# A depthwise stage whose vertical pooling reads fp32 values, and whose remaining operand is split with its four column phases laid apart

## The diff under test

The matrix `vpool` becomes fp32, and the mix multiplies it with `o_in` as loaded, in fp32: one product in place of two in fp16. The split of `o_in` (`o_hi` on ScalarE, `o_lo` on VectorE) is gone. `r_sum` has the padded width of 104, and its split covers all of it, zero margins included (1664 elements of a row in place of 1552). `r_hi` and `r_lo` are written with the column phases apart, so that the moving operand of each `flip` matmul is one contiguous run; the splits read `r_sum` with a step of 4 elements. The row loads wait for the mix in place of the split.

```diff
-        vpool = tile(top, "vpool", [H, P], F16)
+        vpool = tile(top, "vpool", [H, P], F32)
...
-            o_hi = tile(ctx, "o_hi", [H, CB, WQ], F16)
-            o_lo = tile(ctx, "o_lo", [H, CB, WQ], F16)
-            r_sum = tile(ctx, "r_sum", [H, CB, W + 1], F32)
-            r_hi = tile(ctx, "r_hi", [H, CB, WQ], F16)
-            r_lo = tile(ctx, "r_lo", [H, CB, WQ], F16)
+            r_sum = tile(ctx, "r_sum", [H, CB, WQ], F32)
+            r_hi = tile(ctx, "r_hi", [H, PH, CB, WG], F16)
+            r_lo = tile(ctx, "r_lo", [H, PH, CB, WG], F16)
...
+            def phases(part):
+
+                return part[:].rearrange("p k (g f) -> p f k g", f=PH)
...
-                        sp.wait_ge(c_olo, n - DEEP + 1)
+                        sp.wait_ge(c_m, CG * (n - DEEP + 1))
...
-                    pe.wait_ge(c_olo, n + 1)
+                    pe.wait_ge(c_mir, n + 1)
                     pe.wait_ge(c_rlo, n + 1)
-                    terms = ((vpool, o_hi), (vpool, o_lo), (flip, r_hi), (flip, r_lo))
                     for r in range(H // BR):
                         if past(n):
                             pe.wait_ge(c_mlo, CG * n - CG + r + 1)
-                        for k, (place, rows_) in enumerate(terms):
+                        for ph in range(PH):
+                            out = ps_m[r][ph * Q:(ph + 1) * Q, 0:MN].rearrange("p (k g) -> p k g", g=WG)
+                            src = ap(o_in[j], CB * WQ, 0, H, ph, [[WQ, CB], [PH, WG]])
+                            pe.matmul(out, vpool[:, r * Q:(r + 1) * Q], src, start=True, stop=False)
+                        for part in (r_hi, r_lo):
                             for ph in range(PH):
-                                out = ps_m[r][ph * Q:(ph + 1) * Q, 0:MN].rearrange("p (k g) -> p k g", g=WG)
-                                src = ap(rows_, CB * WQ, 0, H, ph, [[WQ, CB], [PH, WG]])
-                                mm = pe.matmul(out, place[:, r * Q:(r + 1) * Q], src, start=(k == 0), stop=(k == 3))
+                                mm = pe.matmul(ps_m[r][ph * Q:(ph + 1) * Q, 0:MN], flip[:, r * Q:(r + 1) * Q],
+                                               part[:, ph].rearrange("p k g -> p (k g)"), start=False, stop=part is r_lo)
                         mm.then_inc(c_m, 1)
...
                 def split_in(t, j, n):
-                    act.wait_ge(c_mir, n + 1)
                     if past(n):
                         act.wait_ge(c_m, CG * n)
-                    act.activation(o_hi[:], o_in[j][:], ACT.Copy).then_inc(c_ohi, 1)
                     act.wait_ge(c_rm, n + 1)
-                    act.activation(r_hi[:, :, PADL:PADL + W + 1], r_sum[:], ACT.Copy).then_inc(c_rhi, 1)
+                    act.activation(r_hi[:], phases(r_sum), ACT.Copy).then_inc(c_rhi, 1)
...
                 def split_in(t, j, n):
-                    dve.wait_ge(c_ohi, n + 1)
-                    dve.tensor_tensor(o_lo[:], o_in[j][:], o_hi[:], ALU.subtract).then_inc(c_olo, 1)
                     dve.wait_ge(c_rhi, n + 1)
-                    dve.tensor_tensor(r_lo[:, :, PADL:PADL + W + 1], r_sum[:], r_hi[:, :, PADL:PADL + W + 1],
-                                      ALU.subtract).then_inc(c_rlo, 1)
+                    dve.tensor_tensor(r_lo[:], phases(r_sum), r_hi[:], ALU.subtract).then_inc(c_rlo, 1)
...
-    c["vpool_d"] = (pooled * inside / WS).astype(np.float16)
+    c["vpool_d"] = (pooled * inside / WS).astype(np.float32)
```

More of the change, by code:

```diff
@@ L1072, in build @@
             c_edge = sem("edges_zeroed")
-            EDGES = 2 * (4 + 2)
+            EDGES = 2 * (4 + 1)
             c_mir = sem("mirrored_column_written")
-            c_ohi = sem("values_hi_split")
-            c_olo = sem("values_lo_split")
             c_sum2 = sem("row_pairs_summed")
@@ L1157, in _ @@
             def _(pool):
-                for part in (*o_in, r_hi, r_lo):
+                for part in (*o_in, r_sum):
                     pool.memset(part[:, :, 0:PADL], 0.0).then_inc(c_edge, 1)
@@ L1285, in rest @@
                     dve.wait_ge(c_sum8, n + 1)
-                    dve.scalar_tensor_tensor(out=r_sum[:, :, 0:W], in0=sum8[:], scalar=1.0 / WS, in1=l_in[j][:],
+                    dve.scalar_tensor_tensor(out=r_sum[:, :, PADL:PADL + W], in0=sum8[:], scalar=1.0 / WS, in1=l_in[j][:],
                                              op0=ALU.mult, op1=ALU.add).then_inc(c_r, 1)
                     dve.wait_ge(c_r, n + 1)
-                    dve.tensor_copy(r_sum[:, :, W:W + 1], r_sum[:, :, W - 2:W - 1]).then_inc(c_rm, 1)
+                    dve.tensor_copy(r_sum[:, :, PADL + W:PADL + W + 1],
+                                    r_sum[:, :, PADL + W - 2:PADL + W - 1]).then_inc(c_rm, 1)
                 def split_in(t, j, n):
-                    dve.wait_ge(c_ohi, n + 1)
-                    dve.tensor_tensor(o_lo[:], o_in[j][:], o_hi[:], ALU.subtract).then_inc(c_olo, 1)
                     dve.wait_ge(c_rhi, n + 1)
-                    dve.tensor_tensor(r_lo[:, :, PADL:PADL + W + 1], r_sum[:], r_hi[:, :, PADL:PADL + W + 1],
-                                      ALU.subtract).then_inc(c_rlo, 1)
+                    dve.tensor_tensor(r_lo[:], phases(r_sum), r_hi[:], ALU.subtract).then_inc(c_rlo, 1)
                 def split_taps(t, j, n):
```

## What the kernel has to compute

```python
ax = _avgpool(jnp.pad(out, ((0, 0), (0, 0), (0, 1), (0, 0)), mode='reflect'), ws, 1, ws // 2 - 1, 0)
ay = _avgpool(jnp.pad(out, ((0, 0), (0, 0), (0, 0), (0, 1)), mode='reflect'), 1, ws, 0, ws // 2 - 1)
out = ax + ay + local
out = jnp.pad(out, ((0, 0), (0, 0), (0, 1), (0, 1)), mode='reflect')
out = _conv(out, w_dw, (ws - 1) // 2, groups=C)
```

## The kernel as it stood

| what | value |
|---|---|
| median of 3 runs (lowest to highest) | 3082.02 us (3072.18 to 3084.09) |
| profiled execution, its own time | 3082.23 us |
| its span in the trace | 3080.4 us |
| TensorE busy, whole span | 2592.0 us (84%) |
| VectorE busy, whole span | 2351.8 us (76%) |
| between 2120 and 2460 us (depthwise stage, 340 us): TensorE busy | 308.49 us |
| the same stretch: VectorE busy | 320.09 us |
| the same stretch: ScalarE busy | 195.74 us |
| the same stretch: GpSimd busy | 95.55 us |
| the same stretch: granted TensorE clock, share of full | 0.99 |

### Profiler output for the unedited kernel

The page is one execution under the profiler, slowest core; times in us unless marked ns, Lnnn a source line. Parts: engine busy times, 40 slices in busy tenths (PEclk is TensorE's granted clock), DMA queues, the critical chain, the costliest instruction groups (busy, mean ns, idle before and its releaser), DMA issues. The chain is left out here.

```text
span 3080.4 us, 75296 instructions
## 1 busy us (share of the span) xinstructions
PE 2592.0 (84%) x25687; PEld 1342.1 (44%) x25687; DVE 2351.8 (76%) x4486; ACT 1874.3 (61%) x3692; POOL 930.5 (30%) x880
## 2 busy tenths in 40 slices
PE   1049888888888898888898888885999994999999
PEld 1014444444444444444444444442444451555555
DVE  5748888888888888888888888887999975556551
ACT  4527777777777777777777777774555554334331
POOL 2004444434444444444444444442222223000000
PEclk9989999999999999999999999997999995999999
DMA  6833333333333333333333333337677646333411
GB/s 230 300 101 77 81 80 80 80 80 80 80 80 80 80 80 80 80 80 80 80 78 76 77 79 80 79 80 170 175 178 183 174 119 199 85 126 90 149 43 47
DMA packets 255605, 329.30 MB, mean 107 GB/s; under 512 B 170112, under 2 KB 221952, under 8 KB 254400
## 3 DMA queue, kind: packets, MB, share of 16 engines
q1 hardware_dynamic: 250480, 323.98, 40.7%
q10 hardware_dynamic: 4560, 2.48, 0.4%
q0 software_dynamic: 384, 1.00, 0.1%
HBM read 140.88 MB, written 100.59 MB: 78 GB/s over the span
## 5 line engine op out<-in xcount | busy, mean ns | idle before, releaser
L902 POOL TENSOR_TENSOR p_lo<-p,p_hi 128x512 f16<-128x512 f32 x576 | 673.3, 1169 | 1128.5 <-ACT p_hi L841 1119.7
L960 DVE TENSOR_SCALAR qblk<-q_st,mask 128x384 f16<-128x384 f16 x1164 | 490.2, 481 | 3.1
L968 DVE TENSOR_REDUCE mx<-ps 128x8 f32<-128x512 f32 x582 | 390.9, 685 | 94.3 <-PE ps L690 85.3
L840 ACT ACTIVATE p<-ps 128x512 f32<-128x512 f32 x576 | 342.8, 595 | 159.4 <-PE ps L715 151.9
L709 PE MATMUL ps<-qblk,k_hi 128*64 128x512 f16 x1152 | 233.7, 402 | 149.7 <-DMA qblk<-qblk 124.3
L841 ACT ACTIVATE p_hi<-ps 128x512 f16<-128x512 f32 x576 | 341.1, 592 | 18.1 <-issue 18.1
L633 PE MATMUL ps_l<-slab_lo,wl_hi 128*128 128x384 f16 x882 | 294.3, 334 | 0.0
L634 PE MATMUL ps_l<-slab_hi,wl_lo 128*128 128x384 f16 x882 | 294.2, 334 | 0.0
L632 PE MATMUL ps_l<-slab_hi,wl_hi 128*128 128x384 f16 x882 | 294.2, 334 | 0.0
L1462 PE MATMUL ps_c<-z_hi,w_hi 128*128 128x384 f16 (+1 forms) x864 | 283.2, 328 | 11.6 <-DVE z_lo L1654 11.6
L1464 PE MATMUL ps_c<-z_hi,w_lo 128*128 128x384 f16 (+1 forms) x864 | 282.8, 327 | 0.0
(11 more groups left out here) (182 smaller groups left out, 6382.1 us busy)
## 6 DMA issues: line engine op xcount, KB each, us to landing
qblk<-qblk SPq DMA_DIRECT2D x194, 384.0 KB, 4.7
xb<-in_x SPq DMA_DIRECT2D x4, 4608.0 KB, 15.6
local_d<-loc SPq DMA_DIRECT2D x48, 384.0 KB, 4.2
attn_d<-o_t SPq DMA_DIRECT2D x48, 384.0 KB, 6.1
o_in<-attn_d SPq DMA_DIRECT2D x128, 144.0 KB, 3.7
l_in<-local_d SPq DMA_DIRECT2D x128, 144.0 KB, 3.7
taps<-in_bands SPq DMA_DIRECT2D x32, 576.0 KB, 5.0
dw_d<-d_out SPq DMA_DIRECT2D x32, 576.0 KB, 4.2
```

The lines of the kernel that those rows point to most:

```text
L840: act.activation(p32[w % SLOTS][:], ps_2[w % 2][:], ACT.Exp)
L902: pool.tensor_tensor(p_lo[w % SLOTS][:], p32[w % SLOTS][:], p_hi[w % SLOTS][:], ALU.subtract).then_inc(s_plo, 1)
L960: last = dve.tensor_scalar(qblk[s % 2][hh][:, h], src, mask[:, h:h + 1], None, ALU.mult)
L968: dve.tensor_reduce(mx[:, w * HALF:(w + 1) * HALF], ps_1[w % 2][:].rearrange("p (h j) -> p h j", h=HALF), AX.X, ALU.max).then_inc(s_max, 1)
```

## Measured

The kernel now needs 4.5% more time.

The kernel after the change takes 3218.97 us (median of 4 runs, 3212.94 to 3222.34) against 3079.11 us before: a ratio of 1.0454, 95% interval 1.0425 to 1.0483. It is 4.5% slower, about 140 us, and outside the range of the prediction.

The account below looks back on a forecast made before the run. The depthwise loop through r_sum, r_hi, r_lo, row sums and GpSimd's sum was taken to bound it: 5.55 plus 7.86 us, about 13.4 us a chunk, some 3 us more over 31 chunks; 3086 us, range 3074 to 3126.

Parts of the forecast that it names:

- the 1.88 us of `o_lo` taken from VectorE: Depthwise stage, 32 chunks: looks like 60 us saved, but expected not to show, as VectorE then idles waiting for r_hi.
- 1.61 us of r_hi (1.50 scaled by 1664/1552), 1.89 us of r_lo, scaled alike: Depthwise chunk: expected times of the ScalarE and VectorE splits of r_sum, scaled from the kernel before by element count.
- the sum: Start of r_sum to end of r_lo: 2.00, 1.61, 1.89 and some 0.05 us hand-over, 5.55 us against 5.44 before.
- the fp32 set, four products of 416 columns side by side, taken at 0.74 us: Mix on TensorE: at full clock, as much as the two fp16 sets it replaces, so the mix gets no longer.
- the arc up to `r_sum`: End of r_lo through row sums and GpSimd's 3.84 us to next r_sum: 7.86 us, expected untouched.
- The way to a slower end that was named: Mix: fp32 sets cost 1.47 us, mix about 1.5 us longer, m_lo 1.2 us late, 3124 us; slower overall had 0.29.
- Its side remark, a lower clock after longer gaps of TensorE: Mix: a lower clock in TensorE's longer gaps would act like the dearer fp32 sets; no size of its own.
- the phases laid apart would pass faster: TensorE: fp16 matmuls, 0.38 us for four of 416 columns before, should pass faster with phases apart; no size given.
- the longer arc around `r_hi` (0.1 us): Depthwise loop: r_sum to r_lo grows from 5.44 to 5.55 us, so the period becomes about 13.4 us, 0.1 us more.

## Looking back

### Why the prediction was wrong

The main cause of the loss is the step with which the new code reads. To lay the four column phases apart, the splits read every fourth fp32 element of `r_sum`, and the fp32 products read every fourth of `o_in`: each element comes from 16 bytes of its own. ScalarE's split of 1664 elements took 3202 ns after, and 1593 ns in a run that differed only in reading neighbours; VectorE's took 3126 and 1887 ns. An fp32 set of four products took 1.45 us with the step and 0.70 us without it, both at the full granted clock. With neighbours read in both places the kernel took 3089.82 us, 1.0033 times the kernel before, against 3218.97 us with the steps.

The Trainium skill, "Advanced Engine Details and Errata", section "SBUF Cachelines", says that SBUF has lines of 16 bytes, that an access on a new line each time is penalised, and that at least two hits on a line hide the latency. For fp32 the runs here agree: against neighbours, one element for each 16 bytes doubled the cost on TensorE and about doubled it on ScalarE (VectorE 1.66 times), and with two elements for each 16 bytes the kernel took 3089.99 us. The runs changed the step of fp32 reads alone, so they do not tell a step of 16 bytes from a step of four elements.

Point by point:

- That the 1.88 us of `o_lo` taken from VectorE would not show, because the wait for `r_hi` takes their place, was right. With neighbours read by the splits and by the fp32 products, VectorE stood idle 1.67 us in front of each `r_lo`, and the kernel was 0.3% slower than before, not faster.
- The step that failed was "1.61 us of r_hi (1.50 scaled by 1664/1552), 1.89 us of r_lo, scaled alike", the sizes of the two splits. It scaled a duration by the element count alone. The two terms measured 3.20 and 3.13 us, and both lie on the path, one after the other: 1.59 + 1.24 = 2.83 us above the sum, where a chunk took 4.32 us more in all (17.64 us against 13.32 us). Undoing the step in the splits alone gave 3117.48 us, so it was worth 101 us.
- The second size that was off was the fp32 set, four products of 416 columns side by side, taken at 0.74 us. That figure came from fp32 products of 128 columns in the preparation, 0.45 us each, halved because their clock was taken to be low. The trace of the kernel before grants them 1.00 (49.20 to 53.40 us), so the halving had no ground; weight loads are recorded for 3.71 of their 4.08 us, so it may be the loads that were priced, which is not shown. That 0.74 us came close to the price with neighbours read (0.70 us at the full clock) was luck. In the kernel after the set took 1.45 us. Four sets made the mix longer, `m_lo` came after GpSimd's sum, and the arc up to `r_sum` grew from 7.87 to 9.16 us. Once the splits read neighbours, undoing the step in the mix as well took the kernel from 3117.48 to 3089.82 us, 28 us.
- The way to a slower end that was named, fp32 sets of 1.47 us with 3124 us, came close to the run in which only the mix kept its step (3117.48 us), but for another reason: it put the price on fp32, and it was the step, so that the two times lie so near is luck too. Its side remark, a lower clock after longer gaps of TensorE, showed too: ahead of a mix TensorE was idle for 3.5 us, and the first 4 us of the mix had a granted clock of 0.65. In the kernel after, that cost little in the fp32 sets, which took 1.46 us there and 1.45 us later at the full clock; the fp16 sets were 0.32 us apart in place of 0.20 us. With neighbours read in both places it cost more, as told below.
- The sign that was there to be read: in the kernel before, four fp16 products of 416 columns side by side, reading every fourth column, passed in 0.38 us, while fp16 products of 384 columns in runs of 24 neighbours started 0.16 to 0.18 us apart (the two lines below). With the phases apart, the same four passed in 0.18 us. The prediction saw that the phases laid apart would pass faster, and did not ask what the engines pay that lay them apart.

```profile
2252.32 0.33 PE L1207 MATMUL ps_d<-m_hi,taps_lo 128*96 128x384 f16 x1
...
2252.48 0.33 PE L1208 MATMUL ps_d<-m_lo,taps_hi 128*96 128x384 f16 x1
```

The last third of a per cent is for the larger part the lower clock. With neighbours read in both places a chunk took 13.57 us against 13.32 us before. In six of 30 chunks the first 5.9 us of the mix had a granted clock of 0.50, `r_sum` no longer waited for GpSimd's sum, and the period was 14.27 us on average; that is 0.17 us of the 0.25 us. The other 24 periods averaged 13.40 us, which leaves 0.08 us, about what the forecast gave the longer arc around `r_hi` (0.1 us).

What stays open is why the clock was low in those six: TensorE was idle for 2.82 to 2.90 us ahead of them, and after idle times of the same length other mixes had 1.00. Open too is whether the step's bytes or its elements count, and a version that keeps the phases in their right columns and reads no 16-byte step was not built.

### What to carry to other kernels

A rearrangement is paid by whoever reads it with the step. Before phases are laid apart for one engine, look up the step, in elements and in bytes, for the engine that does it: here fp32 with a step of 8 bytes was nearly free and with 16 bytes cost 1.7 to 2.1 times, on each of three engines. And where work is taken off a busy engine, ask what wait it filled: `o_lo` ran in the wait for `r_hi`, so taking it out won nothing even with neighbours read.

### What the runs showed of the hardware

- An fp32 element read with a 16-byte step cost about as much on ScalarE as on VectorE: 3202 ns / 1664 = 1.92 ns and 3126 / 1664 = 1.88 ns. On TensorE it is 1.74 ns for a column, if each of a product's two records is counted as one reading of its 416 columns (1.45 us / 832).
- On TensorE an fp16 step of 8 bytes was not free: 0.38 us for a set of 416 columns before (0.91 ns for a column), 0.18 us with the phases apart, both at the full granted clock. By the Trainium skill, "Advanced Engine Details and Errata", section "SBUF Cachelines", two hits on a line hide the latency, which would make it free; the measurement decides. The runs grew from 26 to 416 columns with it, but short runs alone were not dear: products of 384 columns in runs of 24 neighbours started 0.16 to 0.18 us apart in the kernel before. Whether it is the four elements of the step, as in the dear fp32 reads, or its bytes stays open: an fp32 product with neighbours read took 0.84 ns for a column of each record (0.70 us / 832), so 0.91 ns for a step of 8 bytes would hardly have shown in it.
- An fp32 product came as two records and cost 0.70 us for a set with neighbours read, 3.9 times the 0.18 us of an fp16 set. The Trainium skill, "FP8 and Floating Point Precision", section "TensorE Precision Notes", speaks of four passes for true fp32; the ratio agrees.
- With a granted clock of 0.50 a set with a step of 1 took 1.39 us, twice the 0.70 us of the full clock; with a step of 4 it took 1.45 us at the full clock and 1.46 us at 0.50 (2256.72 to 2258.18 us of the kernel after). In these sets the cost of the step hides that of the clock.
